# The four turns of the sums before the four products, and the relation rows of the setup through three buffers

## The chip, the cores and the metric

The kernel is one program on one NeuronCore of a Trainium2 chip. The time is the device time of one execution in microseconds; the time before is the median of three runs. The profile and the trace are those of one further execution.

## The reference, cut to what matters

Four graph layers run one after another over 50000 nodes of 128 features and 25000 edges, each ahead of a residual: `h = relu(layernorm(x))`, `x = x + layer(h)`. The last one is an attention over edges:

```
triple = concat([x[src], x[dst], relation_embedding[edge_type]], axis=1)
c = triple @ W1 + b1
b = leaky_relu(c @ w2, 0.01)
ex = exp(b - segment_max(b, dst)[dst])
alpha = ex / segment_sum(ex, dst)[dst]
out = leaky_relu(segment_sum(c * alpha[:, None], dst), 0.01)
```

The kernel splits `W1` into three blocks of 128 rows, for source, destination and relation. The relation part of `c` takes only 200 different values, so it is made once as a table, and each edge's row is copied from the table to DRAM in the order of the edges. The destination part is the same for all edges of a node and the shares `alpha` of a node add up to 1, so it is one product per node and is added to the node's sum.

## The kernel before, in words

Nodes are handled in 49 steps (`STEPS`) of 1024, each of two halves of 512 nodes. Edges are 196 tiles (`TILES`) of 128.

On GpSimd it writes the relation table to DRAM (L549) and then calls `relation_rows(pool, 0, REL_EARLY)`. A second block, `list_edges`, makes index lists (L759 and on). The third is `run_stages(None, start, ...)`, the first layer norm over all nodes: SP loads `x` and stores `table_a` (L1150), DVE takes statistics (L1249, L1256), ACT writes the normalised rows (L1290). GpSimd has no part in it but the rest of the relation rows, `relation_rows(eng, REL_EARLY, REL_GROUPS)`. The branch `nc.If(is_general > 0)` follows, and its other side begins the layers with `run_windows`: the loads of L1927 on SP, L2339 on DVE.

**The relation rows.** `relation_rows` (L262) copies 28 groups (`REL_GROUPS`), each of 7 tiles (`HS`): seven indirect loads (L273) of 128 rows of 132 floats each into one buffer, a wait for all seven to land, and one store of the buffer to `rel_edges` (L277). Two buffers (`row_ids`, `same`) take turns, so a group waits for the store of two groups before. All seven loads and the store are issued from GpSimd's queue in program order:

```
for k in range(HS):
    ... pool.indirect_dma_start(out=ring[:, k, :], ...).then_inc(got_.sem, 16)
pool.wait_ge(got_.sem, got_.base + 16 * HS * (n + 1))
pool.dma_start(rel_edges[...], ring).then_inc(put_.sem, 16)
```

Eleven groups (`REL_EARLY`) run in the setup block, seventeen beside the first layer norm, which close with one more small store (L280) and a wait for all stores.

**The attention** (`run_attention`, L2389) walks the 98 halves in an order written out by hand, the same loop on every engine. For half `q` PE turns its own rows (L2526) and its source rows (L2534), aggregates half `r = q - 12` (L2561), makes edge products of `q` (L2544) and scores (L2552), and then `node_rows(r)`: for each of four column blocks of PSUM bank 5 a turn of the sum (L2572, with `is_transpose`) and right after it the product of the destination part (L2574), which adds to it. An fp32 product is two passes in the trace, each with its weight load, a turn is one pass. When the last product is done, ACT scales the bank into `node_y` (L2636). ACT's own order is: copy of the turned own rows (L2615), of the turned source rows (L2620), of the sums (L2625), then L2636. The edge products of the next half wait for L2620.

Of the kernel before, what the change touches and what calls it, by code (L numbers as in the profile page):

```python
# [11 lines left out]
P = 128  # L12
# [8 lines left out]
HG = G // 2  # L21
# [10 lines left out]
TILES = -(-E // P)  # L32
# [6 lines left out]
HS = 7  # L39
# [4 lines left out]
HALF = BLOCK // 2  # L44
# [43 lines left out]
def gnn_kernel(nc, x, src, dst, edge_type, a_W1, a_b1, a_W2, a_b2, m_W0, m_W1, m_W2,  # L88
# [7 lines left out]
    def scratch(name, shape):  # L96
        return nc.dram_tensor(name, shape, fp32, kind="Internal").ap()
# [8 lines left out]
    rel_table = scratch("rel_table", [2 * P, REL])  # L106
    rel_edges = scratch("rel_edges", [(TILES + 1) * P, REL])
# [8 lines left out]
    with ctx:  # L116
        def sb(name, shape, dt=fp32):
            return ctx.enter_context(nc.sbuf_tensor(name, shape, dt))
# [3 lines left out]
        def sig(name, per=1, base=0):  # L122
            signals.append(Signal(ctx.enter_context(nc.semaphore(name)), per, base))
            return signals[-1]

        def sigs(name, n, base=0):
            return [sig(f"{name}{k}", 16, base) for k in range(n)]

        wide = [ctx.enter_context(nc.psum_tensor(f"wide{k}", [P, BLOCK], fp32)) for k in range(4)]
        banks = [wide[k // 2][:, (k % 2) * 512:(k % 2) * 512 + 512] for k in range(8)]  # L130

        ident = sb("ident", [P, P])
# [57 lines left out]
        rel_x = carry[:, :, 0:REL]  # L190
# [6 lines left out]
        msg = sb("msg", [P, ES, P + 4])  # L197
        row_ids = sb("row_ids", [P, ES, P])
        same = sb("same", [P, ES, P])
# [14 lines left out]
        added = sigs("added", ES, 16)  # L214
# [39 lines left out]
        inverse_in = sig("inverse_in")  # L254
        var_in = sig("var_in")
        root_in = sig("root_in")
        scale_in = sig("scale_in")
        normed = sig("normed", 1, 4)

        REL_GROUPS, REL_EARLY = TILES // HS, 11  # L260

        def relation_rows(pool, lo, hi):  # L262
            rings = [t[:, :, :].rearrange("p e f -> p (e f)")[:, 0:HS * REL].rearrange("p (k f) -> p k f", k=HS)
                     for t in (row_ids, same)]
            got_, put_ = added[0], added[1]
            for n in range(lo, hi):
                ring = rings[n % 2]
                if n >= 2:
                    pool.wait_ge(put_.sem, put_.base + 16 * (n - 1))
                    own_instruction(pool)  # L270
                for k in range(HS):
                    t = n * HS + k
                    pool.indirect_dma_start(out=ring[:, k, :], out_offset=None, in_=rel_table,  # L273
                                            in_offset=bass.IndirectOffsetOnAxis(ap=type_idx[:, t:t + 1], axis=0))\
                        .then_inc(got_.sem, 16)
                pool.wait_ge(got_.sem, got_.base + 16 * HS * (n + 1))
                pool.dma_start(rel_edges[n * HS * P:(n + 1) * HS * P, :].rearrange("(k p) f -> p k f", k=HS), ring)\  # L277
                    .then_inc(put_.sem, 16)
            if hi == REL_GROUPS:
                pool.dma_start(rel_edges[TILES * P:(TILES + 1) * P, :], ring[:, 0, :]).then_inc(put_.sem, 16)  # L280
                pool.wait_ge(put_.sem, put_.base + 16 * (REL_GROUPS + 1))

        def own_instruction(eng):

            eng.sem_inc(carrier.sem, 1)
# [7 lines left out]
        with ExitStack() as stage:  # L294
# [217 lines left out]
            @block.gpsimd  # L512
            def _(pool):
                done = [1]

                def link(ins):
                    done[0] += 1
                    ins.then_inc(s_act.sem, 1)
                    pool.wait_ge(s_act.sem, done[0])
                pool.memset(raw[:, 4, :], 0.0).then_inc(s_set.sem, 1)  # L520
                pool.memset(ident[:, :], 0.0)
                pool.memset(lower[:, :], 1.0)
                pool.memset(flip[:, :, :], 0.0)
                link(pool.memset(is_127[:, :], 0.0))
                link(pool.affine_select(out=ident[:, :], in_=ident[:, :], compare_op=ALU.not_equal, fill=1.0, base=0,
                                        pattern=[[-1, P]], channel_multiplier=1))
                link(pool.affine_select(out=is_127[:, :], in_=is_127[:, :], compare_op=ALU.not_equal, fill=1.0,
                                        base=1 - P, pattern=[[0, 1]], channel_multiplier=1))

                link(pool.affine_select(out=lower[:, :], in_=lower[:, :], compare_op=ALU.is_gt, fill=0.0, base=0,  # L530
                                        pattern=[[-1, P]], channel_multiplier=1))
                link(pool.affine_select(out=pick_first[:, :], in_=ones[:, :], compare_op=ALU.is_equal, fill=0.0, base=0,
                                        pattern=[[0, P]], channel_multiplier=1))
                link(pool.affine_select(out=pick_last[:, :], in_=ones[:, :], compare_op=ALU.is_equal, fill=0.0,
                                        base=1 - P, pattern=[[0, P]], channel_multiplier=1))
                for c in range(2):
                    link(pool.affine_select(out=flip[:, c, :], in_=flip[:, c, :], compare_op=ALU.not_equal, fill=1.0,
                                            base=c * P - (TILES - 1), pattern=[[1, TILES]], channel_multiplier=1))
                any_dt = dict(allow_small_or_imprecise_dtypes=True)
                pool.iota(iota_p[:, :], pattern=[[1, P]], base=0, channel_multiplier=0, **any_dt)  # L540
                pool.iota(iota_c[:, :], pattern=[[1, COLS]], base=0, channel_multiplier=0, **any_dt)
                pool.iota(part[:, :], pattern=[[P, 2]], base=0, channel_multiplier=1, **any_dt)
                pool.iota(dump[:, :], pattern=[[0, 1]], base=NP, channel_multiplier=1, **any_dt)
                pool.iota(late[:, 0, 0:LATER], pattern=[[BLOCK, LATER]], base=BLOCK, channel_multiplier=0, **any_dt)
                link(pool.memset(zero_b[:, :], 0.0))
                pool.sem_inc(s_set.sem, 1)
                prime(pool, gathered + scattered + added, 0)
                pool.wait_ge(inverse_in.sem, 1)
                pool.dma_start(rel_table.rearrange("(c p) f -> p c f", c=2), rel_x).then_inc(added[2].sem, 16)  # L549
                pool.wait_ge(added[2].sem, added[2].base + 16)  # L550
                relation_rows(pool, 0, REL_EARLY)

            @block.tensor
# [332 lines left out]
                        link(v.tensor_tensor(late[:, 0, 1:2], late[:, 0, 0:1], banks[3][0:1, 0:1], ALU.add))  # L886
                        link(v.tensor_copy(late_i[:, :], late[:, 0, 1:2]))

        for s, n in ((root_in, TILES), (scale_in, 1), (inverse_in, 1), (added[2], 16)):
            s.base += n  # L890
        list_edges()

# [99 lines left out]
        sp, pool, pe, act, dve, v = nc.sync, nc.gpsimd, nc.tensor, nc.scalar, nc.vector, nc.vector  # L992
# [738 lines left out]
        start = dense([], [(node_h, table_a, 0)], normed, (x, 1), dinv, {}, ops=0)  # L1731
# [655 lines left out]
        BATCH, AHEAD, KEEP = 4, 6, 7  # L2387

        def run_attention():  # L2389
# [11 lines left out]
            def deep(tile):  # L2401
                return tile[:, :, :, :].rearrange("p s g f -> p (s g f)")

            turned_own = [node_h[:, k, :, :].rearrange("p g f -> p (g f)") for k in range(DS)] + [feat[k][:, :] for k in range(3)]
# [4 lines left out]
            turned_sum = [deep(in_a)[:, DS * 2 * WIN * P + k * HALF:DS * 2 * WIN * P + (k + 1) * HALF] for k in range(2)]  # L2409
# [48 lines left out]
            with nc.Block() as block:  # L2458
# [60 lines left out]
                def _(pe):  # L2519
# [46 lines left out]
                    def node_rows(r):  # L2566
                        n, h = r // 2, r % 2
                        agg_flat.wait(pe, r)
                        out_left.wait(pe, r - 1)
                        for g in range(HG):  # L2570
                            to = banks[5][:, g * P:g * P + P]
                            nc.tensor.matmul(to, turned_sum[r % 2][:, g * P:g * P + P], ident[:, :], start=g == 0, stop=False,  # L2572
                                             is_transpose=True, skip_group_check=True)
                            last = nc.tensor.matmul(to, turned_own[n % KEEP][:, h * HALF + g * P:h * HALF + g * P + P],  # L2574
                                                    weights[:, W_RD, :], start=False, stop=g == HG - 1, skip_group_check=True)
                        last.then_inc(out_made.of(r), 1)

# [14 lines left out]
                    for q in range(halves_n + late_by):  # L2592
                        r = q - late_by
# [189 lines left out]

        run_stages(None, start, lambda eng: relation_rows(eng, REL_EARLY, REL_GROUPS))
        added[0].base += 16 * TILES
        added[1].base += 16 * (REL_GROUPS + 1)
        before, chained = [s.base for s in signals], chain.base
        with nc.If(is_general > 0):
            clear_sums()  # L2790
# [45 lines left out]
```

## Time and profile before

| | us |
|---|---|
| median of 3 runs | 4115.51 (4111.75 to 4125.8) |
| the profiled execution | 4115.9 |
| its span in the trace | 4114.2 |
| granted TensorE clock, mean | 0.888 |

| engine | busy us | share of the span |
|---|---|---|
| PE, matmuls | 2946.4 | 72% |
| PE, weight loads | 2492.5 | 61% |
| VectorE (DVE) | 2397.7 | 58% |
| ScalarE (ACT) | 1893.5 | 46% |
| GpSimd (POOL) | 2795.9 | 68% |

The span is the time from the first to the last instruction. The setup and the first layer norm take the first 478 us of it and the attention the last 550 us or so; the layers between are not touched by the change. No engine is busy throughout, so a change is worth what it moves in its own stage.

### The profile page before, as it was taken

The page shows a single profiled execution, that of the slowest core. Times are in us where ns is not written, and L with a number is a line of the kernel's source. Part 1 is how long each engine was busy: PE and PEld are TensorE (multiplying, and loading weights), DVE is VectorE, ACT ScalarE, POOL GpSimd, SP SyncE. Part 2 cuts the span into 40 slices and gives each one's busy share as a digit, 9 for nine tenths or more (in the row PEclk, how much of TensorE's full clock was granted, in tenths as well). Part 3 has the DMA queues.
Part 4 walks back from the last instruction along what each step waited for, and adds up shares of the span by engine and source line. Part 5 has one row for each costly group of instructions (what it writes and reads, how often), then busy time and mean ns, then how long its engine had stood idle before and what let it go on. Part 6 is the DMA issues. An engine that isn't in the chain of part 4 may idle for free. (4 is left out here: it accounts for less than half of the span.)

```text
span 4114.2 us, 68060 instructions
## 1 busy us (share of the span) xinstructions
PE 2946.4 (72%) x19190; PEld 2492.5 (61%) x19190; DVE 2397.7 (58%) x8709; ACT 1893.5 (46%) x4552; POOL 2795.9 (68%) x2656
## 2 busy tenths in 40 slices
PE   4600277776777477666665889879887888689997
PEld 1100166665666466666665777767776777477776
DVE  6766488887999634444443223323234777577877
ACT  5857333333555345444444233323233766444444
POOL 5545577756777577777775777677776777575550
PEclk9855599998999788887787999999998999899999
DMA  2279544446888545555554445445455988677774
GB/s 64 66 235 309 174 150 146 153 146 197 277 277 277 166 132 158 156 154 155 158 151 137 139 156 161 159 129 157 155 164 179 287 275 285 193 207 218 214 212 150
DMA packets 444493, 748.78 MB, mean 182 GB/s; under 512 B 74999, under 2 KB 118574, under 8 KB 444146
## 3 DMA queue, kind: packets, MB, share of 16 engines
q1 hardware_dynamic: 302658, 510.60, 38.2%
q0 software_dynamic: 86448, 131.28, 13.5%
q10 hardware_dynamic: 55040, 102.78, 6.6%
q8 instruction: 157, 2.57, 0.3%
q14 instruction: 190, 1.56, 0.1%
HBM read 498.86 MB, written 296.87 MB: 193 GB/s over the span
## 5 line engine op out<-in xcount | busy, mean ns | idle before, releaser
L1992 POOL DMA_INDIRECT t_in_a<-table_b,idx_w x882 | 966.1, 1095 | 368.2 <-issue 360.9
L1992 POOL DMA_INDIRECT t_in_a<-table_a,idx_w x882 | 950.3, 1077 | 306.0 <-issue 273.8
L2017 PE MATMUL wide<-t_in_c,t_in_a 128*128 128x172 f32 x2940 | 559.7, 329 | 323.9 <-DMA t_in_a<-table_b,idx_w 258.5
L2125 ACT ACTIVATE feat<-wide 128x512 f32<-128x512 f32 x490 | 290.6, 593 | 1024.4 <-PE wide L2017 1022.9
L2017 PEld LDWEIGHTS wide<-t_in_c,t_in_a 128*128 128x128 f32 x2940 | 457.5, 199 | 364.1 <-DMA t_in_a<-table_b,idx_w 292.6
L2092 PEld LDWEIGHTS wide<-weights,feat 128*128 128x128 f32 x3920 | 524.2, 199 | 158.5 <-issue 151.9
L2283 DVE TENSOR_TENSOR t_node_y<-wide,bias 128x512 f32<-128x512 f32 x294 | 201.0, 684 | 681.2 <-PE wide L2092 678.5
L2161 ACT ACTIVATE t_node_h<-t_node_y,scale 128x128 f32<-128x128 f32 x1176 | 468.4, 485 | 191.0 <-DVE scale L2334 189.5
L2092 PE MATMUL wide<-weights,feat 128*128 128x128 f32 x3920 | 537.5, 282 | 6.3 <-DVE t_node_y L2289 3.6
L2513 POOL DMA_INDIRECT t_in_a<-table_a,idx_w x294 | 297.1, 1011 | 203.7 <-issue 112.5
L2302 DVE TENSOR_TENSOR t_node_y<-t_node_y,t_in_x 128x1024 f32<-128x1024 f32 x98 | 120.1, 1226 | 482.8 <-ACT t_node_y L2141 480.6
L2211 DVE TENSOR_TENSOR t_in_c<-span_w,loc_w 128x1032 f32<-128x1032 f32 x294 | 360.0, 1225 | 55.9 <-PE wide L2017 55.9
L2044 PE MATMUL wide<-t_in_c,t_in_a 128*128 128x172 f32 x588 | 149.9, 408 | 267.6 <-DMA t_in_a<-table_a,idx_w 267.6
L2131 ACT ACTIVATE feat<-wide 128x512 f32<-128x512 f32 x294 | 166.3, 601 | 332.9 <-PE wide L2044 329.2
L2011 PE MATMUL wide<-raw,t_in_b 128*128 128x128 f32 x2352 | 314.7, 277 | 2.9 <-issue 2.9
L2080 PE MATMUL wide<-feat,weights 128*128 128x512 f32 x588 | 310.2, 610 | 0.0
L2011 PE MATMUL wide<-ident,t_in_b 128*128 128x128 f32 x784 | 124.7, 284 | 258.1 <-DVE t_in_c L2211 254.7
L2011 PEld LDWEIGHTS wide<-raw,t_in_b 128*128 128x128 f32 x2352 | 291.1, 194 | 7.0 <-issue 7.0
L2044 PEld LDWEIGHTS wide<-t_in_c,t_in_a 128*128 128x128 f32 x588 | 121.8, 255 | 279.0 <-issue 267.9
L2054 PEld LDWEIGHTS wide<-weights,feat 128*128 128x128 f32 x2352 | 290.5, 201 | 0.0
L2054 PE MATMUL wide<-weights,feat 128*128 128x128 f32 x2352 | 289.7, 282 | 0.0
L2289 DVE SCALAR_TENSOR_TENSOR t_node_y<-wide,dinv,bias 128x128 f32<-128x128 f32 x784 | 215.5, 341 | 78.4 <-PE wide L2092 78.4
(325 smaller groups left out, 5592.9 us busy)
## 6 DMA issues: line engine op xcount, KB each, us to landing
t_in_b<-table_a SPq DMA_DIRECT2D x196, 512.0 KB
t_in_b<-table_b SPq DMA_DIRECT2D x147, 512.0 KB
xs<-t_node_y SPq DMA_DIRECT2D x147, 512.0 KB
t_in_x<-xs SPq DMA_DIRECT2D x147, 512.0 KB, 7.4
table_b<-t_node_h ACTq DMA_DIRECT2D x98, 512.0 KB, 4.0
table_a<-t_node_h ACTq DMA_DIRECT2D x98, 512.0 KB, 7.9
t_in_x<-in_x SPq DMA_DIRECT2D x194, 256.0 KB, 6.3
table_a<-t_node_h SPq DMA_DIRECT2D x49, 512.0 KB, 5.9
```

The source lines that it names most:

```text
L1992: pool.indirect_dma_start(out=got_rows[:, n % DS, h * WIN + j, :], out_offset=None, in_=st.table, in_offset=bass.IndirectOffsetOnAxis(ap=i ...
L2011: nc.tensor.matmul(spread(to, g), blocks_of[:, k, h * HG + g, :], turn_by, start=g == 0, stop=False, is_transpose=not st.gin, skip_group_c ...
L2017: last = nc.tensor.matmul(by_g[:, :, p0:p0 + WP], got_rows[:, k, h * WIN + j, :], window[:, n % MR, h * WIN + j, :].rearrange("p (g q) -> ...
L2044: last = nc.tensor.matmul(by_g[:, :, p0:p0 + WP], rows_of_[:, h * WIN + j, :], masks_of[:, h * WIN + j, :].rearrange("p (g q) -> p g q", g ...
L2054: last = nc.tensor.matmul(spread(made_bank(q), g), spread(turned_half(q, m), g), weights[:, w, :], start=m == 0, stop=m == 2)
L2080: nc.tensor.matmul(banks[4 + q % 2][:, :], weights[:, W_G1 + blocks[q // 2][0].l, :], flat_half(q), start=True, stop=True).then_inc(mixed_ ...
L2092: last = nc.tensor.matmul(spread(made_bank(q), g), spread(f, g), weights[:, w, :], start=True, stop=True)
L2125: nc.scalar.activation(flat_half(q), sum_bank(q)[:, :], ACT.Copy).then_inc(flat.of(q), 1)
L2161: last = nc.scalar.activation(node_h[:, k, g, :], node_y[:, k, g, :], ACT.Relu, bias=scale[:, k, 1, g:g + 1], scale=scale[:, k, 0, g:g + 1])
L2211: v.tensor_tensor(window[:, n % MR], span_w[:, :, :].to_broadcast([P, 2 * WIN, WC]), loc_w[:, 2 * WIN * i:2 * WIN * (i + 1), :].to_broadca ...
L2289: last = v.scalar_tensor_tensor(out=node_y[:, k, h * HG + g, :], in0=spread(made_bank(q), g), scalar=dinv[:, at:at + 1], in1=bias[:, st.b, :],
L2513: pool.indirect_dma_start(out=got_rows[:, n % DS, h * WIN + j, :], out_offset=None, in_=table_a, in_offset=bass.IndirectOffsetOnAxis(ap=id ...
```

## The change

In `relation_rows` there are three buffers (`msg` is added) with a pair of semaphores each. The store of a group is issued by `keep`, called after the fourth load of the next group, and for the last group of a call at its end. `REL_EARLY` is 15 in place of 11, so 15 groups run in the setup block and 13 beside the first layer norm. The last small store has a semaphore of its own, and the relation table uses `added[7]`. In `node_rows` the four turns are issued first and then the four products, in the same bank with the same start and stop flags.

```diff
-        REL_GROUPS, REL_EARLY = TILES // HS, 11
+        REL_GROUPS, REL_EARLY = TILES // HS, 15
...
-                     for t in (row_ids, same)]
-            got_, put_ = added[0], added[1]
+                     for t in (row_ids, same, msg)]
+            got_, put_ = added[0:3], added[3:6]
+
+            def keep(n):
+                pool.wait_ge(got_[n % 3].sem, got_[n % 3].base + 16 * HS * (n // 3 + 1))
+                pool.dma_start(rel_edges[n * HS * P:(n + 1) * HS * P, :].rearrange("(k p) f -> p k f", k=HS), rings[n % 3])\
+                    .then_inc(put_[n % 3].sem, 16)
             for n in range(lo, hi):
-                ring = rings[n % 2]
-                if n >= 2:
-                    pool.wait_ge(put_.sem, put_.base + 16 * (n - 1))
+                if n >= 3:
+                    pool.wait_ge(put_[n % 3].sem, put_[n % 3].base + 16 * (n // 3))
                     own_instruction(pool)
                 for k in range(HS):
                     t = n * HS + k
-                    pool.indirect_dma_start(out=ring[:, k, :], out_offset=None, in_=rel_table,
+                    pool.indirect_dma_start(out=rings[n % 3][:, k, :], out_offset=None, in_=rel_table,
...
-                        .then_inc(got_.sem, 16)
-                pool.wait_ge(got_.sem, got_.base + 16 * HS * (n + 1))
-                pool.dma_start(rel_edges[n * HS * P:(n + 1) * HS * P, :].rearrange("(k p) f -> p k f", k=HS), ring)\
-                    .then_inc(put_.sem, 16)
+                        .then_inc(got_[n % 3].sem, 16)
+                    if k == HS // 2 and n > lo:
+                        keep(n - 1)
+            keep(hi - 1)
...
                         for g in range(HG):
-                            to = banks[5][:, g * P:g * P + P]
-                            nc.tensor.matmul(to, turned_sum[r % 2][:, g * P:g * P + P], ident[:, :], start=g == 0, stop=False,
-                                             is_transpose=True, skip_group_check=True)
-                            last = nc.tensor.matmul(to, turned_own[n % KEEP][:, h * HALF + g * P:h * HALF + g * P + P],
+                            nc.tensor.matmul(banks[5][:, g * P:g * P + P], turned_sum[r % 2][:, g * P:g * P + P], ident[:, :],
+                                             start=g == 0, stop=False, is_transpose=True, skip_group_check=True)
+                        for g in range(HG):
+                            last = nc.tensor.matmul(banks[5][:, g * P:g * P + P], turned_own[n % KEEP][:, h * HALF + g * P:h * HALF + g * P + P],
                                                     weights[:, W_RD, :], start=False, stop=g == HG - 1, skip_group_check=True)
```

## Rows read from the trace of the kernel before

**Rows 1.** Windows: stretch, length, busy us (instructions) by engine, PEclk, DMA share, GB/s.
```profile
452.00:478.00 26.00, 0.00 (x0) 0.00 (x0) 0.00 (x0) 0.00 (x0) 10.13 (x11) 0.50 0.24 64
```
**Rows 2.** Timeline, all engines, 441 to 480: start, length, engine, line, operation, tiles.
```profile
441.61 0.37 SPq L1150 DMA_DIRECT2D table_a<-t_node_h  x1
...
468.83 0.98 POOL L277 DMA_DIRECT2D rel_edges<-same  x1 [4.05 <-issue]
469.81 0.60 POOL L280 DMA_DIRECT2D rel_edges<-same  x1
478.15 1.95 SPq L1927 DMA_DIRECT2D t_in_b<-table_a  x2
```
**Rows 3.** DMA issues, 430 to 478: size, median us from issue to landing.
```profile
table_a<-t_node_h SPq DMA_DIRECT2D x4, 512.0 KB, 4.4
...
rel_edges<-same POOLq DMA_DIRECT2D x1, 66.0 KB, 3.3
```
**Rows 4.** Timeline of the setup block, GpSimd, and the last VectorE instruction.
```profile
47.65 1.06 POOL L273 DMA_INDIRECT row_ids<-rel_table,top  x1 [2.30 <-DMA rel_table<-carry]
...
177.75 0.98 POOL L277 DMA_DIRECT2D rel_edges<-row_ids  x1 [1.81 <-DMA row_ids<-rel_table,top]
...
192.07 2.60 DVE L689 RECIPROCAL dinv<-dinv 128x392 f32<-128x392 f32 x1
```
**Rows 5.** Groups of GpSimd's instructions, 60 to 178: busy, mean ns, idle before.
```profile
L273 POOL DMA_INDIRECT row_ids<-rel_table,top x35 | 33.7, 962 | 10.7 <-issue 10.7
L273 POOL DMA_INDIRECT same<-rel_table,top x35 | 33.4, 954 | 10.7 <-issue 10.7
```
**Rows 6.** DMA queues (packets, MB, share of 16 engines) and issues, 250 to 430.
```profile
q1 hardware_dynamic: 24210, 45.33, 70.8%
q0 software_dynamic: 4311, 11.55, 24.2%
...
table_a<-t_node_h SPq DMA_DIRECT2D x44, 512.0 KB, 5.9
```
**Rows 7.** Timeline of the layer norm's start: GpSimd's first load, the first node store.
```profile
231.57 0.94 POOL L273 DMA_INDIRECT same<-rel_table,top  x1 [13.70 <-PEq L956]
...
249.28 0.41 SPq L1150 DMA_DIRECT2D table_a<-t_node_h  x1
```
**Rows 8.** Timeline of ACT, 428 to 442.
```profile
432.15 3.19 ACT L1290 ACTIVATE t_node_h<-t_in_x,scale 128x128 f32<-128x128 f32 x8
```
**Rows 9.** Timeline of PE over one half of the attention.
```profile
3782.36 1.02 PE L2552 MATMUL wide<-t_node_h,raw 128*128 128x512 f32 x2
3783.22 0.27 PE L2572 MATMUL wide<-ident,t_in_a 128*128 128x128 f32 x1
...
3783.56 0.27 PE L2572 MATMUL wide<-ident,t_in_a 128*128 128x128 f32 x1
...
3784.55 0.60 PE L2526 MATMUL wide<-ident,t_in_b 128*128 128x128 f32 x4
...
3785.32 1.04 PE L2561 MATMUL wide<-same,t_in_c 128*128 128x172 f32 x6
```
**Rows 10.** Timeline of PE in an earlier layer: eight product passes and what follows.
```profile
2601.53 1.05 PE L2092 MATMUL wide<-weights,feat 128*128 128x128 f32 x8
2602.42 1.06 PE L2011 MATMUL wide<-raw,t_in_b 128*128 128x128 f32 x8
```
**Rows 11.** Windows, columns as in rows 1: the earlier layer, the attention, a stretch before both.
```profile
2600.00:2605.00 5.00, 5.00 (x32) 4.09 (x31) 1.83 (x2) 1.88 (x3) 4.09 (x4) 1.00 0.25 76
3650.00:4040.00 390.00, 356.63 (x2469) 297.18 (x2467) 307.62 (x1075) 187.43 (x527) 224.11 (x222) 1.00 0.71 213
482.00:490.00 8.00, 2.33 (x8) 1.96 (x9) 3.75 (x9) 0.00 (x0) 5.26 (x6) 0.50 0.60 209
```
**Rows 12.** Timeline of PE, 480 to 486.
```profile
483.50 1.08 PE L2011 MATMUL wide<-ident,t_in_b 128*128 128x128 f32 x4 [254.66 <-DVE t_in_c L2211]
```
**Rows 13.** Waits in the attention, 3650 to 4040: us in total, times, longest.
```profile
ACT t_node_y L2636 <- PE wide L2574: 198.7, 74, 2.7
```

More of the change, by code:

```diff
@@ L272, in relation_rows @@
                     t = n * HS + k
-                    pool.indirect_dma_start(out=ring[:, k, :], out_offset=None, in_=rel_table,
+                    pool.indirect_dma_start(out=rings[n % 3][:, k, :], out_offset=None, in_=rel_table,
                                             in_offset=bass.IndirectOffsetOnAxis(ap=type_idx[:, t:t + 1], axis=0))\
-                        .then_inc(got_.sem, 16)
-                pool.wait_ge(got_.sem, got_.base + 16 * HS * (n + 1))
-                pool.dma_start(rel_edges[n * HS * P:(n + 1) * HS * P, :].rearrange("(k p) f -> p k f", k=HS), ring)\
-                    .then_inc(put_.sem, 16)
+                        .then_inc(got_[n % 3].sem, 16)
+                    if k == HS // 2 and n > lo:
+                        keep(n - 1)
+            keep(hi - 1)
             if hi == REL_GROUPS:
-                pool.dma_start(rel_edges[TILES * P:(TILES + 1) * P, :], ring[:, 0, :]).then_inc(put_.sem, 16)
-                pool.wait_ge(put_.sem, put_.base + 16 * (REL_GROUPS + 1))
+                pool.dma_start(rel_edges[TILES * P:(TILES + 1) * P, :], rings[0][:, 0, :]).then_inc(added[6].sem, 16)
+                pool.wait_ge(added[6].sem, added[6].base + 16)
+                for k in range(3):
+                    pool.wait_ge(put_[k].sem, put_[k].base + 16 * len(range(k, REL_GROUPS, 3)))
         def own_instruction(eng):
@@ L548, in _ @@
                 pool.wait_ge(inverse_in.sem, 1)
-                pool.dma_start(rel_table.rearrange("(c p) f -> p c f", c=2), rel_x).then_inc(added[2].sem, 16)
-                pool.wait_ge(added[2].sem, added[2].base + 16)
+                pool.dma_start(rel_table.rearrange("(c p) f -> p c f", c=2), rel_x).then_inc(added[7].sem, 16)
+                pool.wait_ge(added[7].sem, added[7].base + 16)
                 relation_rows(pool, 0, REL_EARLY)
@@ L887, in _ @@
                         link(v.tensor_copy(late_i[:, :], late[:, 0, 1:2]))
-        for s, n in ((root_in, TILES), (scale_in, 1), (inverse_in, 1), (added[2], 16)):
+        for s, n in ((root_in, TILES), (scale_in, 1), (inverse_in, 1), (added[7], 16)):
             s.base += n
@@ L2785, in gnn_kernel @@
         run_stages(None, start, lambda eng: relation_rows(eng, REL_EARLY, REL_GROUPS))
-        added[0].base += 16 * TILES
-        added[1].base += 16 * (REL_GROUPS + 1)
+        for k in range(3):
+            added[k].base += 16 * HS * len(range(k, REL_GROUPS, 3))
+            added[3 + k].base += 16 * len(range(k, REL_GROUPS, 3))
+        added[6].base += 16
         before, chained = [s.base for s in signals], chain.base
```

## The prediction

> **What bounds the kernel now.** The change touches two places, so I read windows and timelines of those and leave the page's averages alone. First the end of the first layer norm. From 452 to 478 PE, DVE and ACT execute nothing, and only GpSimd works, 10.13 us in 11 instructions [rows 1]. The timeline says why: SP issues the stage's last node store at 441.61, GpSimd its last relation stores at 468.83 and 469.81, and the next stage's first load comes at 478.15 [rows 2]. So the relation rows on GpSimd set the end of this stage, some 27 us after the node work's last store. Then the setup block: GpSimd's first relation load is at 47.65 and its last store ends at 177.75 + 0.98 = 178.73, while VectorE is busy until 192.07 + 2.60 = 194.67 [rows 4]. There GpSimd has 15.9 us to spare. Last the attention: ACT's L2636 waits for the last product of the node rows in each of 74 halves, 2.7 us each, and by the code the edge products of the next half wait for ACT's copy behind it (L2620) [rows 13]. That is a ring through PE and ACT of 390 / 74 = 5.27 us a half; a shorter node-rows step would be worth its full length.
>
> **Part 1: the setup block.** A load costs GpSimd (33.7 + 10.7 + 33.4 + 10.7) / 70 = 1.264 us, gaps included [rows 5], so seven cost 8.85. A store costs 0.98 and the gap behind it 0.30, 1.28 together; ahead of it stands a wait of 1.8 to 1.9 us for the landing, with the gap in it [rows 4]; the 0.30 is (10.7 / 35) of [rows 5]. Check on the kernel before: 11 x 8.85 + 11 x (1.9 - 0.3 + 1.28) = 129.0 from 47.65 gives 176.7, to which the trace adds one longer wait of about 1.7 and small change: 178.7 seen. Now the store of a group stands behind four loads of the next, 4 x 1.264 = 5.1 us, so the 1.9 us wait is covered; it remains once, at the call's end. A third buffer means that a group waits for a store of three groups before, long landed. Fifteen groups then end at 47.65 + 0.25 (the first is slower) + 15 x 8.85 + 14 x 1.28 + (1.9 - 0.3 + 0.98) = 201.2. That is 6.5 us after VectorE's 194.67, so the block ends 6.5 us later and everything behind it moves by that: GpSimd, which had spare time, becomes the last engine here. Were the wait not covered (the bound above), it would be 28.9.
>
> **Part 2: beside the layer norm.** GpSimd now has 13 groups. Each costs at least 8.85 + 1.28 = 10.1 us; under load a group took 14 us before, (468.83 - 231.57) / 17 [rows 2, 7]. The two ends are 13 x 10.1 = 132 and 13 x 14.0 = 182 us. Even the long one ends at 231.6 + 6.5 + 182 = 420, before the node work's last store at 441.61 [rows 2]. So the relation rows leave the path, and the node work becomes the end of the stage. It keeps its length or changes it through the DMA engines, which are 95% busy here [rows 6]. From the shares: 0.242 x 180 us for 12.2 groups is 3.57 us of all sixteen engines per group, and 0.708 x 180 for 44 steps is 2.90 per node step. With GpSimd quick, 3.57 / 10.1 = 35% of the DMA time goes to the relation rows for 132 us and a node step takes 2.90 / (0.95 - 0.35) = 4.83 us; afterwards a step is held by ACT, 3.19 + 0.1 = 3.3 us [rows 8], and not by its 2.90. From the first node store at 249.28 + 6.5 = 255.8 [rows 7] to GpSimd's end at 370, (370 - 255.8) / 4.83 = 23.7 of the 48 steps behind it are done, and 24.3 x 3.3 = 80 us follow: an end at 450.2, 2.1 later than by the shift alone. With GpSimd at 14 us a group the same count gives 0.3 later. If the stage were bound by the amount moved and nothing else, it would be up to two groups fewer (15 were in it), 2 x 3.57 / 0.95 = 7.5 us earlier. I take no change, nearest to the second, as the bounds lie on both sides of it. The last node store is then issued at 441.61 + 6.5 = 448.1 and lands 4.4 later [rows 3], 452.5. Before, the last relation store landed at 469.81 + 3.3 = 473.1 and the next stage began 5.0 later, 478.15 [rows 2, 3]: the meeting of the engines and the branch. I keep the 5.0: the next stage begins at 457.5 and the gain is 478.15 - 457.5 = 20.6 us.
>
> The queues: SP has nothing of the relation rows, so its loads and stores pass nothing. On GpSimd each store moves behind four loads, so it lands 5 us later after its loads than it could; nobody reads `rel_edges` before the attention. The page DMA: Bandwidth & Descriptors of the Trainium skill (Queues, rings and completion order) says that each DMA engine serves its queue rows in turn, packet by packet; by that a GpSimd queue that is seldom empty takes more from the node stream early on, the side of the 2.1 us above; by it the time would be 4097. No row here shows how an engine shares its time between the two.
>
> **Part 3: the node rows.** Nothing is added or removed: four turn passes and eight product passes. A turn, its product and the next turn's start lie 0.34 apart, and the twelve passes take 3784.55 - 3783.22 = 1.33 us, 0.1108 each [rows 9]. Turns in a row: seven in 3785.32 - 3784.55 = 0.77, 0.110 each [rows 9]. Products in a row: eight in 0.89, 0.1113 each, at the full clock too [rows 10, 11]. New order: 4 x 0.110 + 8 x 0.1113 = 1.33 us. So the exchange is worth nothing; switching between turns and products costs nothing that these rows show, and adding onto a block just written costs none either. Bounds: all passes at 0.1113 is +0.01 us a half, +0.6 in 98 halves; all at the rate of the 512-column pass, 0.86 / 1024 columns [rows 9], 0.107 a pass, is -0.04 a half, -4 in all. I take 0.
>
> A rule of the Trainium skill speaks against this part: TensorE: Matmul & The Clock Gate (PE-mode transpose) says that the full clock does not engage for transposes, because they do not count as busy in the same way. Here the turns that stood apart now stand together. The trace does not bear it out where turns stand together already: seven in a row in every half, and the granted clock is 1.00 over the whole of 3650 to 4040 [rows 9, 11].
>
> **The sum.** +6.5 (setup block), 0 (node work), -27.1 (the wait for relation rows between a landing at 446.0, 441.61 + 4.4, and one at 473.1), 0 (attention): -20.6 us. The profiled execution took 4115.9, 0.4 over the median of the runs, so **4095.3**, which I give as 4095. A change under 0.3%, 12.3 us, could not be told from none; the bound is 4103.2.
>
> **The rivals.**
> 1. *The layer norm is bound by what it moves.* For: the DMA engines at 95%. Against: once GpSimd is done ACT's 3.3 us is above the 2.90. Time 4095.3 - 7.5 = 4088. Chance 0.11.
> 2. *The turns in a block help.* The passes go at 0.107: 4091. Against: the three pitches above. Chance 0.05.
> 3. *The stores are not hidden in the setup block* (GpSimd's loads in a row wait on each other or land late): a group keeps 8.85 + 1.6 + 1.28 = 11.7 us, 15 groups end at 223.6, the block is 28.9 us late in place of 6.5, the next stage begins at 479.9, and the time is 4117.7, above before. The gain is gone from 11.6 us a group on (20.6 / 14 above 10.1). For: in the trace no second group's loads are ever out beside a first's. Against: the landing is only 1.9 us behind the last load. Chance 0.06.
> 4. *The next stage did not wait for GpSimd*: then only the late setup block counts, 4122. For: 5.0 us between landing and start have no instruction. Against: [rows 1]. Chance 0.02.
> 5. *The clock falls in the node rows*: at the lower level (1.2 GHz) four turns take 1.08 us against 0.60 [rows 9, 12], with the granted clock at 0.50 there [rows 11], and by that ratio the 1.33 us become 2.4. In all 98 halves that is +104 us, 4199; from 20 halves on it eats the gain. Against: turns and products are as many as before within the same 1.33 us. Chance 0.02.
>
> The forecast has 0.74, its own range 4090 to 4101. The range of all, 4087 to 4104, takes in rivals 1 and 2 and the 2.1 us above, and leaves out 3 to 5 and a part of the tails. Faster by over 0.3%: 0.90 less 0.03 for the upper tail, 0.87; the same 0.09 (rival 3 and that tail); slower 0.04.
>
> **What would show it.** In the new trace: the last relation load of the setup block near 197 and its store ending near 201, with loads 1.26 us apart and no wait ahead of the stores but the last; GpSimd's relation rows of the layer norm over between 370 and 420; the last node store near 448; the next stage's first load near 457.5. In the attention the twelve passes in 1.33 us and a half in 5.2 us. A setup block that ends after 210, or a last node store after 455 would make the prediction wrong upwards; an attention shorter by over 3 us or a last node store before 442 downwards.

## The result, and the profile after

| | median us | runs | us |
|---|---|---|---|
| kernel before | 4124.95 | 5 | 4111.75 to 4129.31 |
| changed kernel | 4091.75 | 5 | 4084.22 to 4093.61 |

The ratio is 0.9922, with a 95% interval of 0.990 to 0.9944: 32 us less, between 23 and 41. The kernel before has two runs more than when the prediction was made, and they were longer, so its median moved from 4115.51 to 4124.95. The two profiled executions took 4115.9 and 4093.6, a difference of 22.3.

**Where the first layer norm ends.** This is the timeline of the changed kernel, all engines, from 438 to 449, the answer to [rows 2]:

```profile
437.88 3.55 ACT L1296 ACTIVATE t_node_h<-t_in_x,scale 128x128 f32<-128x128 f32 x9
438.38 3.45 SPq L1156 DMA_DIRECT2D table_a<-t_node_h  x2
448.77 0.39 SPq L1933 DMA_DIRECT2D t_in_b<-table_a  x1
448.88 0.29 DVE L2345 TENSOR_SCALAR raw<-ident,gin_scale 128x128 f32<-128x128 f32 x1 [12.96 <-issue]
```

No GpSimd line is left: the node work's last store (its issue ends at 438.38 + 3.45 = 441.83) comes last, and the next stage's first load follows 6.94 us later, at 448.77. Before, it was 478.15, 29.4 us later. The last node store itself stands where it stood before (its issue ended at 441.98).

**Where the relation rows went.** The store's line in the changed kernel: executions, shortest, median and longest in ns, first and last start.

```profile
L269 POOL DMA_DIRECT2D rel_edges<-row_ids x10: 978/984/1024, 61.5 to 372.2; - x10
L269 POOL DMA_DIRECT2D rel_edges<-same x9: 978/981/987, 71.3 to 352.3; - x9
L269 POOL DMA_DIRECT2D rel_edges<-msg x9: 968/981/993, 81.2 to 362.1; - x9
```

The last group is stored at 372.2 and not at 468.83, 70 us ahead of the node work. From one group to the next it is (81.2 - 61.5) / 2 = 9.85 us. GpSimd's timeline around the first two stores of the setup block shows how:

```profile
60.57 0.95 POOL L277 DMA_INDIRECT same<-rel_table,top  x1 [0.30 <-issue]
61.51 1.02 POOL L269 DMA_DIRECT2D rel_edges<-row_ids  x1
62.84 0.97 POOL L277 DMA_INDIRECT same<-rel_table,top  x1 [0.30 <-issue]
...
70.38 0.95 POOL L277 DMA_INDIRECT msg<-rel_table,top  x1 [0.30 <-issue]
71.33 0.98 POOL L269 DMA_DIRECT2D rel_edges<-same  x1
```

The wait of 1.8 to 1.9 us ahead of a store [rows 4] is gone, and with it the 0.30 us that stands between two loads: a store starts as the load ahead of it ends. At the end of the setup block it looks so, GpSimd again, the answer to the rest of [rows 4]:

```profile
193.15 0.95 POOL L277 DMA_INDIRECT msg<-rel_table,top  x1 [0.31 <-issue]
197.28 0.98 POOL L269 DMA_DIRECT2D rel_edges<-msg  x1 [3.19 <-issue]
202.35 0.13 POOL L765 IOTA list_first<- 128x3 f32 x1 [4.08 <-ACTq L761]
```

GpSimd had issued all by 198.26 and then did nothing for 4.08 us before the next block began. VectorE ended at 196.02 here. In the kernel before, VectorE ended this block at 194.67, and the next block began at 195.19.

**The node work beside them.** DMA queues in the changed kernel, from 250 to 370 with relation rows, against [rows 6]:

```profile
q1 hardware_dynamic: 15003, 28.09, 67.2%
q0 software_dynamic: 4155, 11.22, 32.8%
...
table_a<-t_node_h SPq DMA_DIRECT2D x27, 512.0 KB, 6.3
```

and from 370 to 430, with almost no relation rows:

```profile
q1 hardware_dynamic: 9476, 17.76, 85.1%
q0 software_dynamic: 197, 0.61, 3.8%
...
table_a<-t_node_h SPq DMA_DIRECT2D x18, 512.0 KB, 3.9
```

The kernel before has this in the first of the two stretches, 250 to 370:

```profile
q1 hardware_dynamic: 16188, 30.32, 70.7%
q0 software_dynamic: 2861, 7.67, 24.0%
```

So in the first stretch the two shares add up to 100% now, and to 95% before. These are two of the changed kernel's node stores, the first and the one nearest to the end of GpSimd's work (SP's timeline):

```profile
256.35 0.41 SPq L1156 DMA_DIRECT2D table_a<-t_node_h  x1
...
370.45 0.41 SPq L1156 DMA_DIRECT2D table_a<-t_node_h  x1
```

There are 27 steps between them, 114.1 / 27 = 4.2 us each. The 21 that follow up to the last store, issued at 441.46, take 71.0 / 21 = 3.4 us each, with the DMA engines at 89%.

**The attention.** PE over one half, the answer to [rows 9]:

```profile
3745.31 0.60 PE L2577 MATMUL wide<-ident,t_in_a 128*128 128x128 f32 x4
3745.74 1.06 PE L2580 MATMUL wide<-weights,t_node_h 128*128 128x128 f32 x8
3746.64 0.60 PE L2532 MATMUL wide<-ident,t_in_b 128*128 128x128 f32 x4
```

Four turns take 0.43, eight products 0.90, together 1.33 us, as before. And the waits from 3628 to 4018, the answer to [rows 13]:

```profile
ACT t_node_y L2642 <- PE wide L2580: 198.6, 74, 2.7
```

That is 198.6 us in 74 waits, against 198.7 in 74 before. The granted clock is 1.00 over this stretch, as it was before.

### The profile page after: what moved, and what is told of

It reads as the page before. It is cut to its first block and busy times, and to the rows that moved or that the text cites. A ratio compares the mean times of both kernels' runs of the same rounds, so it can differ in the third digit from the quotient of the medians.

```text
span 4091.9 us, 68061 instructions
## 1 busy us (share of the span) xinstructions
PE 2956.3 (72%) x19190; PEld 2502.7 (61%) x19190; DVE 2402.6 (59%) x8709; ACT 1893.5 (46%) x4552; POOL 2819.3 (69%) x2656
## 5 line engine op out<-in xcount | busy, mean ns | idle before, releaser
L1998 POOL DMA_INDIRECT t_in_a<-table_a,idx_w x882 | 970.5, 1100 | 367.3 <-issue 277.3
L2519 POOL DMA_INDIRECT t_in_a<-table_a,idx_w x294 | 299.3, 1018 | 202.2 <-PE wide L2540 90.6
L2308 DVE TENSOR_TENSOR t_node_y<-t_node_y,t_in_x 128x1024 f32<-128x1024 f32 x98 | 120.3, 1228 | 482.0 <-ACT t_node_y L2147 479.9
```

What stands on the lines that cost most here:

```text
L1998: pool.indirect_dma_start(out=got_rows[:, n % DS, h * WIN + j, :], out_offset=None, in_=st.table, in_offset=bass.IndirectOffsetOnAxis(ap=i ...
L2519: pool.indirect_dma_start(out=got_rows[:, n % DS, h * WIN + j, :], out_offset=None, in_=table_a, in_offset=bass.IndirectOffsetOnAxis(ap=id ...
```

## The experiments

In each kernel's trace the same four things are read. "GpSimd" is when the issue of its last store in the setup block ends, "lists" when the block behind it begins, "node work" the length from the start of the first to the end of the last node store, "next" the first load of the stage behind the layer norm. The ratio is to the kernel before on the same chip.

| kernel | GpSimd | lists | node work | next | median us | ratio (95%) |
|---|---|---|---|---|---|---|
| before | 178.73 | 195.19 | 192.7 | 478.15 | 4124.95 | |
| changed | 198.26 | 202.35 | 185.5 | 448.77 | 4091.75 | 0.9922 (0.990 to 0.9944) |
| e1, node rows alone | 177.47 | 194.77 | 193.5 | 477.68 | 4124.96 | 1.0005 (0.9996 to 1.0014) |
| e2, relation rows alone | 198.48 | 202.76 | 186.8 | 450.46 | 4092.95 | 0.9926 (0.9913 to 0.994) |
| e3, two buffers, 15 early | 225.39 | 231.07 | 190.6 | 483.03 | 4129.2 | 1.0012 (1.0002 to 1.0022) |
| e4, late rows apart | 199.80 | 203.94 | 162.2 | 564.38 | 4210.93 (one run) | |
| e5, three buffers, 11 early | 157.59 | 196.04 | 194.4 | 450.60 | 4088.67 | 0.992 (0.9906 to 0.9933) |
| e6, three buffers, 14 early | 187.89 | 196.17 | 184.9 | 441.73 | 4080.77 | 0.9907 (0.9891 to 0.9922) |
| e7, no drain | 198.18 | 198.19 | 185.4 | 444.70 | 4086.32 | 0.9916 (0.9902 to 0.9929) |
| e8, changed again | 197.70 | 201.91 | 184.3 | 447.30 | 4088.59 | 0.9923 (0.9909 to 0.9937) |
| e9, 14 early again | 186.60 | 195.13 | 187.3 | 442.06 | 4078.04 | 0.9905 (0.9887 to 0.9923) |

### Which half of the change makes the gain: e1 and e2

e1 puts the new `node_rows` into the kernel before; e2 takes it out of the changed kernel.

```diff
 for g in range(HG):
-    to = banks[5][:, g * P:g * P + P]
-    nc.tensor.matmul(to, turned_sum..., is_transpose=True, ...)
-    last = nc.tensor.matmul(to, turned_own..., ...)
+    nc.tensor.matmul(banks[5][:, g * P:g * P + P], turned_sum..., is_transpose=True, ...)
+for g in range(HG):
+    last = nc.tensor.matmul(banks[5][:, g * P:g * P + P], turned_own..., ...)
```

> The kernel before with the new order of turns and products alone. My theory (the order is worth nothing, all the gain lies in the relation rows): time of the kernel before within 3 us, twelve passes of a half in 1.33 us, a half in 5.22 us, the next stage after the layer norm still beginning near 478. Rival (the order carries part of the 32 us between the medians of after and before): faster by 3 us or more, with a half below 5.20 us.

> The changed kernel with the old order of turns and products. My theory: as the changed kernel, within 3 us, next stage after the layer norm at 448 to 450. Rival: slower than the changed kernel by 3 us or more.

e1 has the time of the kernel before: 1.0005, and the interval leaves no more than a gain of 0.04%, 1.6 us. e2 has the time of the changed kernel. The order of turns and products is worth nothing that these runs can tell, and the relation rows are worth all. PE in e1, over one half:

```profile
3766.64 0.60 PE L2571 MATMUL wide<-ident,t_in_a 128*128 128x128 f32 x4
3767.07 1.06 PE L2574 MATMUL wide<-weights,t_node_h 128*128 128x128 f32 x8
3767.97 0.27 PE L2526 MATMUL wide<-ident,t_in_b 128*128 128x128 f32 x1
```

The twelve passes take the same 1.33 us once more, 3767.97 - 3766.64.

### The stores not hidden: e3

```diff
-REL_GROUPS, REL_EARLY = TILES // HS, 11
+REL_GROUPS, REL_EARLY = TILES // HS, 15
```

This is done in the kernel before, with its two buffers.

> The old relation rows (two buffers, each store waited for before the next group) with 15 groups in the setup block, and the old node rows. It is the third rival of the prediction made real. My theory: a group takes 11.7 us, the fifteenth group's store ends near 224, the list block begins near 228 (in the changed kernel 202.35), the layer norm's 13 groups end with the node work at the latest, the next stage begins near 470 to 476; time 3 to 8 us below the kernel before. Rival (the number of groups moved, not the buffering, made the gain): next stage near 450, time as the changed kernel.

The ratio says 0.12% slower than before, 5 us, with an interval that just leaves out none, so my expectation of a small gain was wrong. GpSimd in e3:

```profile
224.41 0.98 POOL L277 DMA_DIRECT2D rel_edges<-row_ids  x1 [1.95 <-DMA row_ids<-rel_table,top]
231.07 0.13 POOL L759 IOTA list_first<- 128x3 f32 x1 [5.68 <-ACTq L755]
```

and SP:

```profile
472.58 3.45 SPq L1150 DMA_DIRECT2D table_a<-t_node_h  x2
483.03 1.97 SPq L1927 DMA_DIRECT2D t_in_b<-table_a  x2
```

GpSimd's end at 225.39 is as expected, but the block closes 5.68 us later, where I had put 4, and the node work behind it takes 190.6 us, which I had not added up: the last node store is at 476.0, and the stage behind begins 7.0 later. So the node work became the last here too, but 35.9 us later through the setup block. Fifteen early groups with the old two buffers lose what they bring; whether the three buffers alone make the gain is shown by e5 below. No run parts the third buffer from the later place of the store: the change brings both, and "the buffering" stands for the two together.

### What a relation group costs the node work: e4 and e5

e4 takes the late groups out of the layer norm's block.

```diff
-run_stages(None, start, lambda eng: relation_rows(eng, REL_EARLY, REL_GROUPS))
+run_stages(None, start)
+with nc.Block() as block:
+    @block.gpsimd
+    def _(pool):
+        relation_rows(pool, REL_EARLY, REL_GROUPS)
```

> The changed kernel, with the 13 late groups moved out of the layer norm's block into a block of their own behind it, so that the node work runs with no relation rows beside it. It is slower on purpose by the 130 us of that block; what counts is the length of the node work, 48 steps from the first node store to the last (192.4 us before, 185.3 after). Theory A (once alone a step is held by ACT, 3.3 us): 158 to 162 us, so each of the 13 groups costs 1.8 to 2.1 us of node work. Theory B (a step is held by the DMA engines at 2.90 us of all sixteen, with them saturated): 139 to 146 us.

The node work takes 162.2 us, as theory A has it: alone it is held by ACT. Windows and DMA queues of e4 from 270 to 400 agree:

```profile
270.00:400.00 130.00, 0.00 (x0) 0.00 (x0) 108.55 (x747) 122.17 (x338) 0.00 (x0) 0.50 0.88 304
```

```profile
q1 hardware_dynamic: 21099, 39.52, 87.8%
```

ACT is busy for 122 of 130 us and the DMA engines for 88%. With 13 groups beside it the node work takes 185.5, so a group costs (185.5 - 162.2) / 13 = 1.8 us (1.6 to 1.9 over the other kernels with three buffers), half of the 3.57 us of DMA time that it takes by the prediction's estimate. The rest would fit into the 12% that the node work leaves idle: 23.3 + 0.12 x 185.5 = 45.6 us for 13 x 3.57 = 46.4. Before the change fifteen groups, counted from the stage's start, fell into the node work's time and cost (192.7 - 162.2) / 15 = 2.0 each. e3 tells the number of groups from their pace: it too has thirteen beside the node work, at the old pace of 14 us a group, and its node work takes 190.6 us. So some 2 of the 7.2 us by which the changed kernel's node work is shorter go with two groups fewer, and some 5 with the quicker pace; these are single traces, and the changed kernel's own relatives with thirteen groups lie between 184.3 and 186.8.

e5 is the changed kernel with `REL_EARLY` at 11.

> The changed kernel with 11 groups in the setup block, as before the change, and 17 beside the layer norm. Theory (a group beside the node work costs it 1.8 us, and 15 early groups cost the setup block 7.2): the list block begins at 195, GpSimd's last store is at about 400, the node work from first to last store takes 162 + 17 x 1.8 = 193 us, the last node store ends at 442 and the next stage begins at 449, as in the changed kernel, so time within 2 us of it: three buffers with the deferred store make the whole gain and the move to 15 none. Rival (the move to 15 is part of the gain, as a lighter layer norm): next stage at 455 or later and time above the changed kernel by 5 us or more.

The node work took 194.4 us for 193 expected, the next stage began at 450.6 for 449, and the ratio of 0.992 is the changed kernel's 0.9922. So the move from 11 to 15 early groups was worth next to nothing: it made the node work 8.9 us shorter and let the block of the lists begin 6.3 us later. The three buffers and the later store make the gain with eleven early groups too. DMA queues of e5 from 250 to 400 are full throughout:

```profile
q1 hardware_dynamic: 19447, 36.43, 68.7%
q0 software_dynamic: 5143, 13.69, 32.1%
```

### What the end of a block waits for: e7

```diff
-block = stage.enter_context(nc.Block())
+block = stage.enter_context(nc.Block(no_gpsimd_drain=True))
```

> The changed kernel with the setup block closed without GpSimd's drain. In the changed kernel the last store of the block is issued by 198.26, lands at 201.2, and the next block begins at 202.35. Theory (the end of a block waits for what GpSimd has issued to land): without the drain the list block begins at 198.5 to 199.5, 3 to 4 us earlier, and so does all behind it. Rival (the 4.1 us are the fetching of the next block's instructions or a fixed cost of GpSimd arriving last): it still begins at 202 or later.

GpSimd in e7:

```profile
197.20 0.98 POOL L269 DMA_DIRECT2D rel_edges<-msg  x1 [3.08 <-POOLq L300]
198.19 0.16 POOL L765 IOTA list_first<- 128x3 f32 x1
```

The next block's first instruction follows the store's issue at once. In the changed kernel 4.08 us lay between, and this row of its DMA issues, 196 to 203, says what was under way in them, with its us to landing:

```profile
rel_edges<-msg POOLq DMA_DIRECT2D x1, 462.0 KB, 3.9
```

The store landed at 197.28 + 3.9 = 201.2, and 1.2 later the block began. Taking the wait away is worth 4.2 us (202.35 to 198.19) in the setup block, and the next stage begins at 444.70, 4.1 earlier. In the time it can't be told: the ratios 0.9916 and 0.9922 have intervals that overlap. The rival as I had put it, the next block's instructions or a fixed cost of GpSimd coming last, fell.

What e7 shows is that the 4.1 us are the wait at the block's end. It does not by itself show that this wait is for the landing and not of a fixed length, since a store of the same size is under way at this point in all these kernels. The end of the layer norm speaks for the landing. In the kernel before GpSimd came last there with everything landed, and the next stage began 5.0 us behind that landing; in e2 GpSimd had long been done, and its last node store, by its DMA issues from 442 to 446, took 2.8 us to land:

```profile
table_a<-t_node_h SPq DMA_DIRECT2D x1, 512.0 KB, 2.8
```

It was issued at 442.88 and landed at 445.7, and the next stage began at 450.46, 4.8 later. So GpSimd coming last with nothing under way costs at most 0.2 us. Two numbers stay open. In e3 the store lands 4.0 us after its issue, at 228.4, and the block begins 2.7 us behind that and not 1.2. In e4, where GpSimd has a block of its own, its last store lands at 552.53 + 3.4 = 555.9, and the next stage begins 8.4 us later and not 5.0.

### The number of early groups that fits: e6, e8 and e9

e6 and e9 are the changed kernel with `REL_EARLY` at 14, e8 is the changed kernel once more.

> The changed kernel with 14 groups in the setup block. Theory: GpSimd's last store there ends at 188.5, and even with 4.1 us for the end of the block it is ready before VectorE (194.7), so the list block begins at 195.2, and not at 202.35; one group more beside the node work costs 1.8. The next stage begins 5.4 us earlier than in the changed kernel, at 443 to 444, and the time is 5 us lower, near 4084 to 4088. Rival (the one group more costs what it moves, 3.6 us or more, and part of the 7.2 is not GpSimd's): next stage at 446 or later, time within 2 us of the changed kernel.

> The changed kernel once more, on the same chip as the next two, to compare it with them directly. Theory: next stage after the layer norm at 448 to 451; ratio to the kernel before 0.991 to 0.994.

> 14 groups in the setup block once more. Theory: next stage at 441 to 443, time 5 to 8 us below the changed kernel's of the same call. Rival (the 4080.8 of the first time was a quick set of runs of the layers between): within 3 us of it.

GpSimd at the end of e6's setup block:

```profile
186.91 0.98 POOL L269 DMA_DIRECT2D rel_edges<-same  x1 [1.93 <-DMA same<-rel_table,top]
196.17 0.13 POOL L765 IOTA list_first<- 128x3 f32 x1 [8.29 <-ACTq L761]
```

GpSimd is ready with time to spare, its landing included, and the block ends with VectorE. The one group more beside the node work can't be seen in its length: 184.9 and 187.3 us with fourteen early, 185.5 and 184.3 with fifteen. The next stage begins at 441.73 and 442.06, against 448.77 and 447.30: 6.1 us earlier on average, for 5.4 expected. Against e5, with eleven early, it is 8.7 us earlier, so the groups twelve to fourteen bring what the fifteenth mostly takes away. The times agree in their direction, 4080.77 and 4078.04 against 4091.75 and 4088.59; e8 and e9, from the same chip, are 10.6 apart in their medians, and 4088.95, the longest of e9, is above the shortest of e8, 4081.2. So of that difference the traces account for some 6, and the intervals of the ratios still touch. With 14 early groups the kernel is the best that was run, 38 to 39 us below the kernel before (ratios 0.9907 and 0.9905).

## Why the prediction was right, point by point

It forecast 4095 within 4087 to 4104, and faster. The time is 4091.75. The sign and what made it were right; three terms of the sum were off, two of them the same way, and that the time still came out so close is in part luck, as the end of this section says.

- **What bounds: right.** GpSimd's relation rows set the end of the first layer norm. With them gone from its end, the next stage moved by 29.4 us; e2 shows that they alone do it.
- **The stores hide behind the next loads: right, and a little more.** I counted 10.13 us a group and the end at 201.2. It was 9.85 and 198.26, because a store needs no 0.30 us gap behind a load. That is 14 x 0.3 = 4.2 us less. The last wait was 3.19 us in place of 1.9.
- **The setup block's end: 6.5 forecast, 7.2 measured, by luck.** The prediction let the block end when GpSimd has issued. It ends 4.08 us later, 1.2 after GpSimd's last store has landed (e7). GpSimd's end was 2.9 too late in my sum, the 4.1 us behind it were missing, and 0.5 of a meeting of the engines was there before as well: -2.9 + 4.1 - 0.5 = 0.7.
- **The node work keeps its length: wrong.** It became 192.7 - 185.5 = 7.2 us shorter, which is what rival 1 gave (7.5), a rival that had a chance of 0.11. The step that failed is the DMA share of 0.95 that I kept for the stretch with relation rows. With the loads of a second group out behind the first the engines are busy for 100% there. With 1.00 in place of 0.95 the same sum gives 2.90 / (1.00 - 0.35) = 4.46 us, and with the 32.8% that the relation rows took in place of 35% it gives 4.3; 4.2 was measured and 4.83 computed. So 27 steps were done by then and not 23.7. The second half of that sum, 3.3 us held by ACT once GpSimd is done, was right: 3.4, and e4 has 3.4 over the whole stage, 161.8 us from the start of its first node store to the start of its last for 48 steps. Rival 1's own reason, that the stage is bound by the amount it moves and nothing else, is right for the first stretch alone: behind it the engines are at 89% and ACT holds, a group costs 1.8 us, not 3.6, and e3 with the same thirteen groups needs 5 us more.
- **Landing and branch: 9.4 forecast, 7.3 measured,** from 441.46, where the last node store is issued, to 448.77. The term that was too large is the landing. The 4.4 us were those of node stores with relation rows beside them [rows 3]; in the changed kernel the relation rows are over by then, the store before the last lands after 2.7 us, and in e2 the last one after 2.8. This line is of the changed kernel, 437 to 441:

```profile
table_a<-t_node_h SPq DMA_DIRECT2D x1, 512.0 KB, 2.7
```

With 2.7 for the landing 4.6 us are left for the meeting of the engines and the branch, 4.8 in e2, near the 5.0 forecast.

- **The node rows: right.** 1.33 us for the twelve passes, and e1's 1.0005. The rule of the Trainium skill that spoke against it (TensorE: Matmul & The Clock Gate, PE-mode transpose) did not show: the turns in a block run at 0.11 us each in the new order too, the pitch that they had before [rows 9], with the granted clock at 1.00 from 3628 to 4018.

Together: the next stage 29.4 us earlier for 20.6 forecast. Of the 8.8 us between, 6.6 is the place of the last node store (448.1 forecast, 441.46 measured) and 2.1 is landing and branch, 1.7 of it the landing. The two profiled executions differ by 22.3 only, because the layers between, which the change does not touch, took longer in the profile after. From the first load of the first layer to that of the sixth it is 2600.2 us in the kernel before and 2606.1 in the changed one; the others have 2603.2 (e1), 2606.8 (e2), 2601.2 (e6), 2596.0 (e8) and 2598.1 (e9), in no order with the change. The ratio of 0.9922, 32 us, agrees with the 29.4.

The number is closer than the sum behind it. Taken from the 4115.9 of the profile before, 29.4 us less would have been 4086.5, just below the range; the 5.9 us of the layers between and 1.3 of what follows them brought the profiled execution to 4093.6. And the median before, 4115.51 when the forecast was made, has since become 4124.95. The gain that was forecast, 20.6 us, is two thirds of what was measured.

Rival 3's condition was made real in e3, which has 15 early groups and no third buffer: the next stage began at 483.03 for 479.9, and the time was above the kernel before. Rival 2 fell with e1, rival 4 with the 29.4 us by which the next stage moved, and rival 5 with the clock and the pitches above.

## What to carry to other kernels

Where one engine works alone between two stages, ask what in its queue waits: here it waited for its own loads ahead of each of 28 stores, and a third buffer with the store put behind the next loads ended its work 97 us sooner and took 29 us off the stage. Work moved under another engine's time is free until that engine is done and no further: the fourteenth group fitted beside VectorE, and the fifteenth made the setup block wait for more than it saved. And count a block's end by the landing of what GpSimd has issued and a little more (1.1 to 1.2 us in the changed kernel, e2, e4 and e8, 2.7 in e3), not by its last instruction.

## What the runs showed that I had not expected

- The end of a block waits behind GpSimd's last issue: 4.08 us with one 462 KB store under way that lands after 2.9 of them, 5.68 in e3, 0.01 where the wait is left out. That the landing is what is waited for fits all of it but 1.5 us of e3.
- A plain store that follows an indirect load on GpSimd's queue starts without the 0.30 us gap that stands ahead of every load here.
- The DMA engines go from 95% to 100% busy in the same stretch when a second group's loads stand behind the first, and the node work, which leaves 12% of them idle, pays for the added traffic only half of what it takes of them: 1.8 us of 3.6.
- The same 512 KB store lands after 6.3 us (median) with relation rows beside it and after 2.7 to 2.8 with none at the stage's end, so a landing is to be taken from a stretch with the traffic that it will have.
- The same layers take 2596 to 2608 us from one profiled execution to the next, which sets what a single execution can tell.
